# Probabilities normalised before the transposes, in a one-core attention layer: one opening of the score banks, V's projection in parts

**Trace summary.** How to read it: one execution, slowest core, us unless ns; L and a number is a source line. 1 busy time by engine, 2 the same in 40 slices (tenths; PEclk the granted TensorE clock), 3 DMA queues, 4 the chain that set the end, 5 groups by cost and what they waited for, 6 DMA issues and landing times.

```text
span 86.1 us, 1355 instructions
## 1 busy us (share of the span) xinstructions
PE 74.3 (86%) x534; PEld 44.5 (52%) x534; DVE 54.0 (63%) x113; ACT 32.1 (37%) x56; POOL 23.2 (27%) x17
## 2 busy tenths in 40 slices
PE   0029589997999899999999999999899999999950
PEld 0013053552344785446866555466478648786840
DVE  4488999987367556004406994898953428668670
ACT  2400441000571980001059749752649703460000
POOL 7990049900000006991000000079910000000000
PEclk9999999999999999999999999999999999999999
DMA  2999999999999999999999999930000000000122
GB/s 21 338 365 424 426 426 430 426 423 419 356 428 419 413 419 425 415 419 417 415 417 413 411 394 355 399 131 13 0 0 0 8 0 0 0 0 0 61 78 105
DMA packets 5878, 22.83 MB, mean 265 GB/s; under 512 B 624, under 2 KB 2288, under 8 KB 4208
## 3 DMA queue, kind: packets, MB, share of 16 engines
q1 hardware_dynamic: 5584, 22.68, 66.0%
q10 hardware_dynamic: 288, 0.07, 0.4%
HBM read 22.22 MB, written 0.52 MB: 264 GB/s over the span
## 4 chain that ended last, share of the span: by engine, by line
PE 63%; DMA 21%; DVE 6%; SPq 4%; ACT 2%; issue 1%; ACTq 0%
PE bank L795 25%; DMA raw<-ctx_dram 21%; PE bank L869 13%; PE bank L962 9%; PE bank L761 3%; SPq L294 3%; PE bank L822 2%; PE bank L833 2%; DVE ctxq L632 2%; DVE rmax L630 2%; ACT ctxq L362 1%; PE bank L846 1%; PE bank L789 1%; PE bank L811 1%; PE bank L854 1%
## 5 line engine op out<-in xcount | busy, mean ns | idle before, releaser
L869 PE MATMUL bank<-raw,turned 128*128 128x512 f32 (+2 forms) x48 | 15.3, 455 | 0.0
L795 PE MATMUL bank<-wq,nT 128*128 128x512 f32 x32 | 14.9, 599 | 0.0
L560 DVE TENSOR_SCALAR ctxq<-raw,sc,par 128x1024 uint8<-128x1024 f32 (+1 forms) x15 | 12.3, 870 | 3.0 <-DMA raw<-ctx_dram 1.8
L736 PE MATMUL bank<-warmb 128*128 128x512 bf16 x17 | 6.9, 555 | 5.9 <-DVE stats L526 5.9
L761 PE MATMUL bank<-ctxq,shift_parts 128*64 128x512 f16 x64 | 10.4, 406 | 0.9 <-DVE ctxq L560 0.6
L869 PEld LDWEIGHTS bank<-raw,turned 128*128 128x128 f32 x48 | 8.6, 190 | 4.6 <-issue 4.0
L795 PEld LDWEIGHTS bank<-wq,nT 128*128 128x128 f32 x32 | 5.7, 190 | 5.1 <-issue 5.0
L453 POOL TENSOR_SCALAR x0r<-xs,rowsum 128x1024 f32<-128x1024 f32 x1 | 5.1, 5125 | 5.5 <-DVE rowsum L573 5.5
L736 PEld LDWEIGHTS bank<-warmb 128*128 128x128 bf16 x17 | 1.9, 127 | 9.0 <-issue 8.9
L761 PEld LDWEIGHTS bank<-ctxq,shift_parts 128*64 128x64 f16 x64 | 3.5, 115 | 6.0 <-DVE ctxq L560 2.6
L362 ACT ACTIVATE ctxq<-raw,par,sc 128x512 uint8<-128x512 f32 (+1 forms) x3 | 2.9, 959 | 9.8 <-DMA raw<-ctx_dram 9.2
(11 more groups left out here) (116 smaller groups left out, 116.7 us busy)
## 6 DMA issues: line engine op xcount, KB each, us to landing
raw<-ctx_dram SPq DMA_DIRECT2D x7, 1024.0 KB, 12.2
wq<-wq_dram SPq DMA_DIRECT2D x4, 1024.0 KB, 22.2
raw<-wo_dram SPq DMA_DIRECT2D x4, 1024.0 KB, 21.8
raw<-ctx_last_dram SPq DMA_DIRECT2D x2, 512.0 KB, 19.3
wk<-wk_dram SPq DMA_DIRECT2D x1, 1024.0 KB, 22.7
wv<-wv_dram SPq DMA_DIRECT2D x1, 1024.0 KB, 21.1
raw<-qwT_dram SPq DMA_DIRECT2D x1, 1024.0 KB, 21.6
xs<-x_dram SPq DMA_DIRECT2D x1, 512.0 KB, 3.7
```

The costliest lines, as they stand in the source:

```text
L560: nc.vector.tensor_scalar(to[:, cols], ctx_words(b, k, cols), sc[:, 1:2], par[:, Z2:Z2 + 1], ALU.mult, ALU.add).then_inc(s_u8, 1)
L736: nc.tensor.matmul(spare[:, 0:HALF], warmb[:, 0:P], warmb[:, :], start=True, stop=True)
L795: last = nc.tensor.matmul(dst, nT[:, k, :], weight(k), start=(k == 0), stop=(k == KT - 1))
L869: last = nc.tensor.matmul(WOP[j][:, 0:n], cT[:, k, :], wo_row[:, k, row0:row0 + n], start=(k == 0), stop=(k == KT - 1))
```

**Old kernel.**

| what | value |
|---|---|
| median of three runs | 87.8 us |
| the profiled execution's own time | 87.89 us |
| span of the profiled execution | 86.1 us |
| busy TensorE (PE), VectorE (DVE), ScalarE (ACT), GpSimd (POOL) | 74.3, 54.0, 32.1, 23.2 us |
| chain that ended last: PE, DMA, DVE, ACT | 63%, 21%, 6%, 2% |
| granted TensorE clock | 9 in every slice |

**Reference program.**

```python
x = x + xattn(layernorm(x), ctx_4096, scales, zero_points)
n = layernorm(x)
q, k, v = n @ Wq.T, n @ Wk.T, n @ Wv.T              # (2, 64, 1024), 256, 256
q, k = rotary(q), rotary(k)
scores = einsum("bhgtd,bhkd->bhgtk", q, k) / sqrt(32)
attn = softmax(where(causal, scores, min))
x = x + einsum("bhgtk,bhkd->bhgtd", attn, v) @ Wo.T
n = layernorm(x)
x = x + n @ (qweight * scales).T + bias + 2 * (n @ lora_A.T) @ lora_B.T
```

**Modification.** The exponentials of each half are multiplied by the inverse of their row sums on VectorE before TensorE transposes them, so that the spreading, the transposes, the copies and the multiplications of the inverse sums go. The results of the attention are then copied, three by ScalarE and the last by VectorE. The mask is 512 wide instead of 256, and each score bank is opened once, with the two halves side by side. V's projection is cut in four parts that stand later on TensorE, its load is issued behind the third load of Wq, and V is taken in three copies instead of four. The queries of the second half are finished sooner, and their scores stand ahead of all products with Wo. The buffers of PSUM and the row sums of Wo are dealt out anew.

```diff
@@ -107,7 +107,7 @@
         q1T = sb("q1T", [P, KT, P], BF16)
         shift_parts = sb("shift_parts", [P, 2, T], F16)
         identb = sb("identb", [P, P], BF16)
-        maskb = sb("maskb", [P, G, T], BF16)
+        maskb = sb("maskb", [P, A * G, T], BF16)
         stats = sb("stats", [P, 2, 6], F32)
         mv = sb("mv", [P, 2], F32)
         psum = sb("psum", [P, 3, 3], F32)
@@ -169,9 +167,9 @@
         SCO = [bank[2], bank[3], bank[4], bank[5]]
         score_pairs = [banks[:, (2 + 2 * j) * HALF:(4 + 2 * j) * HALF].rearrange("p (r n) -> p r n", r=2)
                        for j in range(2)]
-        PTP = [bank[2], bank[4]]
-        CTP, RIP = [[bank[0], bank[1]], [bank[3], bank[5]]], [bank[6], bank[7]]
-        WOP = [bank[0], bank[1], bank[6]]
+        PTP = [[bank[0], bank[6]], [bank[2], bank[4]]]
+        CTP = [[bank[1], bank[0]], [bank[3], bank[5]]]
+        WOP = [bank[0], bank[6], bank[7]]
         FFP = [bank[5], bank[7], bank[1]]
         LDP = bank[0]
         LUP = [bank[6], bank[2]]
@@ -305,7 +301,7 @@
                 if c == 0:
                     sp.dma_start(aTs[:, :, :], aT.rearrange("p (k n) -> p k n", k=KT)).then_inc(s_aT, 16)
                     sp.dma_start(bTs[:, :], bT).then_inc(s_bT, 16)
-                if c == 1:
+                if c == 2:
                     sp.dma_start(wv[:, :, :], wv_in).then_inc(s_wv, 16)
             sp.wait_ge(s_u8, B * (KT - 2) + 1 + len(LAST_PIECES))
@@ -368,7 +364,7 @@
                 act.wait_ge(s_ctx[KT - 1 + j], 16)
                 quantise_second(KT - 1, cols)
             act.wait_ge(s_tabs, 16)
-            nc.scalar.activation(maskb[:, :, :], cst[:, C_MASK:C_MASK + T].unsqueeze(1).to_broadcast([P, G, T]),
+            nc.scalar.activation(maskb[:, :, :], cst[:, C_MASK:C_MASK + T].unsqueeze(1).to_broadcast([P, A * G, T]),
                                  ACT.Copy).then_inc(s_mb, 1)
             centre_last(1, x1)
             for j, (k, n) in enumerate(PIECES[0:2]):
@@ -391,42 +387,48 @@
             def take_pT(a, j):
                 act.wait_ge(s_pt, 2 * a + j + 1)
-                nc.scalar.activation(pT[:, a, 2 * j:2 * j + 2], PTP[j][:, :], ACT.Copy).then_inc(s_pT, 1)
-
-            def take_inverse(a):
-                act.wait_ge(s_rt, a + 1)
-                nc.scalar.activation(ripS[:, a], RIP[a][:, :], ACT.Copy).then_inc(s_rip, 1)
-
-            def sum_wo(k):
+                nc.scalar.activation(pT[:, a, 2 * j:2 * j + 2], PTP[a][j][:, :], ACT.Copy).then_inc(s_pT, 1)
+
+            def take_attention(a, x):
+                act.wait_ge(s_c, a + 1)
+                nc.scalar.activation(cT[:, 4 * a + x:4 * a + 4:2, :],
+                                     CTP[a][x][:, 0:2 * P].rearrange("p (m t) -> p m t", m=2), ACT.Copy).then_inc(s_cT, 1)
+
+            def take_values():
+                act.wait_ge(s_v, 1)
+                act.wait_ge(s_nw, 8)
+                nc.scalar.activation(v2[:, 0, :], VP[:, 0:2 * P], ACT.Copy, scale=rs[:, 1, 4:5]).then_inc(s_v2, 1)
+                for x in range(2):
+                    toks = slice((1 - x) * T, (2 - x) * T)
+                    nc.scalar.activation(v2[x * T:(x + 1) * T, 1, :], VP[toks, 0:2 * P], ACT.Copy,
+                                         scale=rs[toks, 1, 4:5]).then_inc(s_v2, 1)
+
+            def sum_wo(n, k):
                 act.wait_ge(s_wo[k // 2], 16)
-                if k >= 3:
-                    act.wait_ge(s_ws, k - 2)
-                nc.scalar.activation(unused[k % 2], wo[:, k, :], ACT.Copy,
+                if n >= 2:
+                    act.wait_ge(s_ws, n - 1)
+                nc.scalar.activation(unused[n % 2], wo[:, k, :], ACT.Copy,
                                      accum_out=wo_sum[:, k:k + 1]).then_inc(s_ws, 1)
             take_queries(0)
-            act.wait_ge(s_v, 1)
-            act.wait_ge(s_nw, 8)
-            for b in range(B):
-                toks = slice(b * T, (b + 1) * T)
-                for x in range(2):
-                    nc.scalar.activation(v2[x * T:(x + 1) * T, b, :], VP[toks, 0:2 * P], ACT.Copy,
-                                         scale=rs[toks, 1, 4:5]).then_inc(s_v2, 1)
-            sum_wo(0)
             exponent(0, 0)
+            sum_wo(0, 0)
             exponent(0, 1)
+            sum_wo(1, 1)
             take_pT(0, 0)
             take_pT(0, 1)
-            take_inverse(0)
-            for k in (2, 3, 4):
-                sum_wo(k)
+            take_values()
             take_queries(1)
-            sum_wo(5)
+            take_attention(0, 0)
+            take_attention(0, 1)
+            sum_wo(2, 2)
             exponent(1, 0)
+            sum_wo(3, 4)
             exponent(1, 1)
+            sum_wo(4, 5)
             take_pT(1, 0)
             take_pT(1, 1)
-            take_inverse(1)
+            take_attention(1, 0)
             nc.scalar.activation(warm[:, :], warm[:, :], ACT.Sqrt).then_inc(s_warm, 1)
             act.wait_ge(s_qw, 16)
             nc.scalar.activation(*wide(WIDEN[3]), ACT.Copy).then_inc(s_qwf, 1)
@@ -625,46 +627,45 @@
             def shift(a, j):
                 n = 2 * a + j + 1
                 dve.wait_ge(s_s, a + 1)
-                s4 = score_pairs[j][:, :, 0:2 * P].rearrange("p r (i t) -> p r i t", i=G)
+                s4 = score_pairs[j][:, :, 2 * P * a:2 * P * (a + 1)].rearrange("p r (i t) -> p r i t", i=G)
                 top = rmax[:, a, 2 * j:2 * j + 2]
                 nc.vector.tensor_reduce(top, s4, AX.X, ALU.max).then_inc(s_max, 1)
                 dve.wait_ge(s_max, n)
                 nc.vector.tensor_tensor(sS[:, a, 2 * j:2 * j + 2], s4, top.unsqueeze(3).to_broadcast([P, 2, G, T]),
                                         ALU.subtract).then_inc(s_sub, 1)
-            def inverse_sums(a):
-                for j in range(2):
-                    dve.wait_ge(s_exp, 2 * a + j + 1)
-                    nc.vector.tensor_reduce(rsum[:, a, 2 * j:2 * j + 2], eS[:, a, 2 * j:2 * j + 2], AX.X,
-                                            ALU.add).then_inc(s_sum, 1)
-                dve.wait_ge(s_sum, 2 * a + 2)
-                nc.vector.reciprocal(rinv[:, a], rsum[:, a]).then_inc(s_inv, 1)
-                dve.wait_ge(s_inv, a + 1)
-                by_head = rinv[:, a].rearrange("p r i -> p i r").unsqueeze(3).to_broadcast([P, G, R, DH])
-                nc.vector.tensor_copy(rinvX[:, a, :].rearrange("p (i r d) -> p i r d", i=G, d=DH),
-                                      by_head).then_inc(s_rX, 1)
-
-            def normalise(a):
-                dve.wait_ge(s_c, a + 1)
-                dve.wait_ge(s_rip, a + 1)
-                for x in range(2):
-                    nc.vector.tensor_tensor(cT[:, 4 * a + x:4 * a + 4:2, :],
-                                            CTP[a][x][:, 0:2 * P].rearrange("p (m t) -> p m t", m=2),
-                                            ripS[:, a, x:G:2, :], ALU.mult).then_inc(s_cT, 1)
+            def probabilities(a, j):
+
+                n = 2 * a + j + 1
+                dve.wait_ge(s_exp, n)
+                nc.vector.tensor_reduce(rsum[:, a, 2 * j:2 * j + 2], eS[:, a, 2 * j:2 * j + 2], AX.X,
+                                        ALU.add).then_inc(s_sum, 1)
+                dve.wait_ge(s_sum, n)
+                nc.vector.reciprocal(rinv[:, a, 2 * j:2 * j + 2], rsum[:, a, 2 * j:2 * j + 2]).then_inc(s_inv, 1)
+                dve.wait_ge(s_inv, n)
+                e4 = eS[:, a, 2 * j:2 * j + 2]
+                nc.vector.tensor_tensor(e4, e4, rinv[:, a, 2 * j:2 * j + 2].unsqueeze(3).to_broadcast([P, 2, G, T]),
+                                        ALU.mult).then_inc(s_p, 1)
+
+            def take_last_attention():
+                dve.wait_ge(s_c, 2)
+                nc.vector.tensor_copy(cT[:, 5:KT:2, :],
+                                      CTP[1][1][:, 0:2 * P].rearrange("p (m t) -> p m t", m=2)).then_inc(s_cTd, 1)
             shift(0, 0)
             shift(0, 1)
-            inverse_sums(0)
-            row_sum(1)
-            normalise(0)
+            probabilities(0, 0)
+            probabilities(0, 1)
             dve.wait_ge(s_q, 2)
             rotate(2, QP[1][:, :], qr[:, HALF:E], rot[:, HALF:E], 16)
+            row_sum(3)
             row_sum(6)
-            row_sum(7)
             shift(1, 0)
             shift(1, 1)
-            inverse_sums(1)
-            normalise(1)
+            probabilities(1, 0)
+            probabilities(1, 1)
+            row_sum(7)
+            take_last_attention()
             dve.wait_ge(s_o, 1)
             nc.vector.tensor_scalar(mean[:, 2:3], WOP[0][:, 0:1], -1.0 / E, mean[:, 1:2],
@@ -797,13 +798,17 @@
             def open_scores(r):
-                nc.tensor.matmul(SCO[r][:, 0:2 * P], identb[:, :], maskb[:, :, :].rearrange("p i t -> p (i t)"),
+                nc.tensor.matmul(SCO[r][:, :], identb[:, :], maskb[:, :, :].rearrange("p i t -> p (i t)"),
                                  start=True, stop=False, skip_group_check=True)
 
             def queries(a, k0, k1):
```

(75 more changed lines are left out.)

**After the run.** The kernel needs nearly the same time, 0.23% less.

The changed kernel takes 87.60 us (median of 8 runs, 87.44 to 87.75), against 87.81 us for the kernel before (8 runs, 87.76 to 87.85). The ratio is 0.9977, with a 95% interval from 0.9966 to 0.9988: faster by 0.2 us, where 1.6 us were forecast. The time lies 0.4 us above the range.

A forecast was written before the change was run, and what follows sets the result against it. TensorE was taken to bound the kernel from 40 us: 1.48 us of work removed, some 0.6 us of waiting for V added, other waits of a few tenths each gone, a gain of about 1.6 us to 86.2 us, range 85.5 to 87.2.

The forecast's parts named there:

- V's wait: Before the first attention, TensorE was expected to wait some 0.6 us while V's three copies of about 0.47 us run.
- the other waits: Waits after the second attention and before the last exponentials, a few tenths each, were expected to go, against V's 0.6 us.
- TensorE bounds the stretch: From 40 us on TensorE sets the time; dropping two transposes and a second score-bank opening takes 1.48 us off the end.
- The wider opening of the score banks: The wider first opening falls where TensorE waits for VectorE's normalisation, so nothing was counted for it.
- VectorE's added work: Sum, reciprocal and multiplication, 3.2 us for two pieces; in the second half, earlier scores and Wo products cover it nearly wholly.
- The price of the multiplication: VectorE's new multiplication in each softmax piece was taken to last like the subtraction's 0.69 us.
- The wait for the result of the second attention: After the second attention, the wait for the normalised result was expected to go, a few tenths.
- The way to the other side: Second half's softmax uncovered: 3.2 us and V's copies on the path outweigh 1.48 us, giving about 88.8 us; slower: 0.11.

**Why the prediction was wrong.**

The main cause of the small gain (87.60 us against 87.81, where 86.2 were forecast): the new multiplication on VectorE, which normalises the exponentials, and the casts of weights on GpSimd hold each other up, and the last multiplication ends the path of the second half's softmax. It took 1.43 us instead of 0.69. With the casts held back until the last probabilities are ready, and nothing else altered, the changed kernel takes 86.77 us instead of 87.60, so this collision alone took 0.83 us of a gain of 1.05, and without it the time would have lain in the forecast range of 85.5 to 87.2 us. The other 0.55 us of the 1.6 that were forecast lie in V's wait and in the other waits, both put too favourably; their shares were not measured apart.

Point by point:

- **TensorE bounds the stretch, and 1.48 us of its work go.** Right. From 40 us to the first product with Wo of the second half its busy time fell from 25.58 to 24.14 us, by 1.44 us.
- **The wider opening of the score banks costs nothing.** Right. From the end of the quantised product to the first product with K's weights it is 2.61 us before (26.83 to 29.44) and 2.63 us after (26.80 to 29.43); TensorE's wait of 0.3 us for the normalisation has turned into opening.
- **The second half's scores come about 3 us earlier, and the products with Wo cover VectorE's added work nearly to the end.** The scores ended at 56.15 instead of 58.85, 2.7 us earlier. This is the step that failed, by one term: sum, reciprocal and multiplication were put at 3.2 us for two pieces, and took 3.89 us (58.91 to 62.80), of which 0.74 us is the second multiplication's excess. The products behind the scores gave out at 62.4, and TensorE then stood for 0.48 us. The price of the multiplication was taken from the subtraction, which reads PSUM and SBUF and does take 0.69 us under the same casts; alone, the multiplication takes 0.69 us too. The multiplication reads both inputs from SBUF. What GpSimd runs in those microseconds had no term in the forecast.
- **V's copies leave TensorE some 0.6 us of waiting.** Right in place, too small: 0.92 us. Three copies of 0.47 to 0.48 us follow each other from 52.94 to 54.41. Yet with two of the three left out the kernel takes 87.63 us, no less: the softmax then starts 0.86 us earlier and meets the casts twice (1.60 and 1.43 us). With the casts held back as well the same edit is worth 0.69 us, 86.08 us against 86.77.
- **Other waits, a few tenths each, go.** Too generous: for a sum of 1.6 us they had to give 0.72. TensorE's idle time in the stretch was 0.26 us in all before the change, so no more could come back. The wait for the result of the second attention, which was to go, is not in the trace of the kernel before: four products stood there, from 65.06 to 65.92, and the next one followed at once. Only two are left behind it after the change, and a wait of about 0.2 us is new (0.63 us in the chain for products that take 0.43). With 0.26 in place of 0.72 the forecast's own terms give 1.1 us and not 1.6. That the kernel with the casts held back gained 1.05 us is close to this partly by chance, as V's wait was 0.92 us and not 0.6.

The way to the other side, with both pieces of the softmax bare on the path, did not come: TensorE stood for 0.48 us of it, less than the multiplication's excess. The 88.8 us given for that way do not follow from its terms, as 87.8 less 1.48 plus 3.2 is 89.5 before V's copies are counted.

What collides is told by which instructions were stretched while a cast ran: the multiplication with both inputs in SBUF (0.69 to 1.43 us), a copy from SBUF to SBUF (0.43 to 1.26 us) and the subtraction of a mean from SBUF to SBUF (0.75 to 1.11 us). Subtractions with one input in PSUM (0.69 us) and row sums read from SBUF (0.67 us) kept their times. The copy and the subtraction of a mean read one large tensor only, so two inputs in SBUF are not what all the stretched instructions have in common. It goes both ways: the cast that began just behind a multiplication took 2.35 us instead of 1.89.

The Trainium skill, "SBUF — State Buffer", section "Who interferes with whom", states that VectorE and GpSimd share one pair of SBUF ports, that an instruction of VectorE with two SBUF inputs contends there with one of GpSimd that reads SBUF, and that whichever comes first keeps the pair until it is done. The traces agree for the multiplication: the second one ended 0.55 us after the cast, 0.14 short of its own 0.69 us, and the cast's excess of 0.46 us lies within the 0.60 us that the first multiplication still ran when the cast began at 59.89. That it is a port at which the two meet is the page's statement; the runs here show the collision and what it costs. In the kernel before, the casts lie from 57.16 to 62.74 over the whole of the second half's softmax, so the collision could have been suspected ahead of time.

That two of V's copies cost nothing while the casts stand was shown by leaving them out; whether another order of V's parts would win the 0.69 us with the whole computation in place is left open, since it was not tried.

**What to carry to other kernels.**

When an instruction moves to VectorE, look at what GpSimd runs in the same microseconds and from where both read: a price taken from an instruction that reads PSUM need not hold for one with both inputs in SBUF, which went from 0.69 to 1.43 us here under a cast. Work of an engine that nobody waits for can still delay a path by stretching another engine's instruction, and the profile shows it as a longer instruction, not as a wait of that instruction. Two losses in a row cannot simply be added: leaving out two copies of V was worth nothing where the casts stood in the way behind them (87.63 against 87.60 us), and 0.69 us where they did not.

**What the runs showed of the hardware that was not expected.**

A copy of 512 elements went from 0.43 to 1.26 us, and its kernel from 87.82 to 88.67 us, only because three casts, for which nobody was waiting, had been started later. And a VectorE instruction can come off almost free by starting first: the multiplication that began 0.12 us ahead of a cast lost 0.03 us, and the next one, which began inside that cast, lost 0.74 us.
